# Routing and experts of one kernel: order of the places, source of the scatters, and loads of the first experts' weights

## The edit

- `place_of`, the last step of a tile's place, stands ahead of DVE's wait for the down products and the update of x, not behind.
- The scatters read the token numbers from the constant table; the copies to `token_of` and their semaphores are gone.
- The stage buffers of the experts' weights lie over `ratio0` and the first BitNet weight, which now live to the end. SP loads gate and up of experts 0 and 1 in the fused stage behind the stores of tile 13, and their down weights behind those of tile 14.
- The routing weights are stored ahead of the reading back of the lists.
- The transfers that zero the spare rows of the output are issued at the start of the fused stage.
- In the experts block ACT begins with a one-element Silu; gate and up of expert 0 are prepared, then the rows of tile 0, then down of expert 0. The preparation of expert 1 moves into the steps of tiles 0 and 1.
- ACT's wait before the last tile's copy is written by the running tile number.

```diff
@@ bitnet_route, sync
                 sp.wait_ge(mixed, done(i + 1))
                 sp.dma_start(S["rows"][i * P:(i + 1) * P, 0:C], S["ratio"][1][:, i, :]).then_inc(stored, 16)
+                if i == TILES - 3:
+                    sp.wait_ge(q_done, done(TILES))
+                    for e in range(AHEAD):
+                        load_gate_up(sp, A, S, e)
+                if i == TILES - 2:
+                    sp.wait_ge(gate_done, done(TILES * NCH))
+                    for e in range(AHEAD):
+                        load_down(sp, A, S, e)
+            sp.wait_ge(stored, 16 * TILES)
+            sp.wait_ge(weighed, 1)
+            sp.dma_start(S["rows"][0:TOKENS, C:ROW].rearrange("(n p) e -> p n e", p=P), weight).then_inc(weight_out, 16)
             for s in scattered:
                 sp.wait_ge(s, 64 * (TILES // 2))
             sp.dma_start(S["list"][:, 0:E * JT], S["lists"].rearrange("(p a) b -> p (a b)", p=P)).then_inc(listed, 16)
-            sp.wait_ge(stored, 16 * TILES)
-            sp.wait_ge(weighed, 1)
-            sp.dma_start(S["rows"][0:TOKENS, C:ROW].rearrange("(n p) e -> p n e", p=P), weight).then_inc(weight_out, 16)
@@ bitnet_route, gpsimd
             nc.gpsimd.iota(S["list"][:], pattern=[[0, E * JT + 1]], base=TOKENS, channel_multiplier=1).then_inc(blank, 1)
+            for n in range(XS):
+                here = slice(n * (P // XS), (n + 1) * (P // XS))
+                nc.gpsimd.dma_start(S["out"][TOKENS:TOKENS + P, :][here, :].rearrange("p (a c) -> p a c", a=4),
+                                    S["zrow"][here, 0:P].unsqueeze(1).to_broadcast([P // XS, 4, P]).bitcast(F32)).then_inc(S["added"][n], 16)
...
-                def name_tokens():
-                    r, half = i - SCATTER_LAG, ii - SCATTER_LAG // 2
-                    if r >= 2:
-                        pool.wait_ge(scattered[par], half * 64)
-                    nc.gpsimd.tensor_copy(token[par][:], S["token"][:, r:r + 1]).then_inc(named, 1)
-                    pool.wait_ge(named, done(r + 1))
-                    pool.wait_ge(placed, done(r + 1))
-                    pool.sem_inc(named_ready, 1)
+                r = i - SCATTER_LAG
                 def scatter(k):
                     nc.gpsimd.indirect_dma_start(S["lists"], bass.IndirectOffsetOnAxis(place[par][:, k:k + 1], 0),
-                                                 token[par][:], None, bounds_check=P * 512 - 1).then_inc(scattered[par], 16)
+                                                 S["token"][:, r:r + 1], None, bounds_check=P * 512 - 1).then_inc(scattered[par], 16)
                 if on.scatter:
-                    name_tokens()
+                    pool.wait_ge(placed, done(r + 1))
@@ bitnet_route, vector
+                if on.route_back:
+                    place_of()
                 if on.back:
                     dve.wait_ge(down_done, done(j + 1))
                     nc.vector.scalar_tensor_tensor(out=col(S["x"], j), in0=ps_y[:], scalar=bs[:, 1 - par, 7:8],
                                                    in1=col(S["x"], j), op0=ALU.mult, op1=ALU.add).then_inc(x_done, 1)
-                if on.route_back:
-                    place_of()
@@ experts, sync
             for e in range(E):
-                load_gate_up(e)
+                if e >= STAGES:
+                    sp.wait_ge(up_low, done(e - STAGES + 1))
+                if e >= AHEAD:
+                    load_gate_up(sp, A, S, e)
                 if e:
                     gate_up_landed(e - 1)
-                load_down(e)
+                if e >= STAGES:
+                    sp.wait_ge(d_low, done(e - STAGES + 1))
+                if e >= AHEAD:
+                    load_down(sp, A, S, e)
@@ experts, gpsimd
-            for n in range(XS):
-                here = slice(n * (P // XS), (n + 1) * (P // XS))
-                nc.gpsimd.dma_start(S["out"][TOKENS:TOKENS + P, :][here, :].rearrange("p (a c) -> p a c", a=4),
-                                    S["zrow"][here, 0:P].unsqueeze(1).to_broadcast([P // XS, 4, P]).bitcast(F32)).then_inc(added[n], 16)
@@ experts, scalar (vector alike, with prepare_low and rows_low)
                     nc.scalar.activation(sg[:, par, :], ps_g[par][:], ACT.Silu).then_inc(silu_done, 1)
+                    if isinstance(t, int) and t < 2:
+                        for part in ((GATE, UP), (DOWN,))[t]:
+                            prepare_high(1, part, 0)
...
-                    act.wait_ge(added[(n - 1) % XS], (four + (n - 1) // XS) * 16 + 16)
-                    nc.scalar.activation(y[:, (n - 1) % XS, :], ps_y[1 - par][:], ACT.Copy).then_inc(y_done, 1)
-            for part in (GATE, UP, DOWN):
-                prepare_high(0, part, 0)
+                    if mid:
+                        act.wait_ge(added[(n - 1) % XS], (four + (n - 1) // XS) * 16 + 16)
+                        to_row = y[:, (n - 1) % XS, :]
+                    else:
+                        act.wait_ge(added[1], four * 16 + 16)
+                        act.wait_ge(added[3], four * 16)
+                        to_row = y[:, bass.ds((t + XS - 1) % XS, 1), :].rearrange("p a c -> p (a c)")
+                    nc.scalar.activation(to_row, ps_y[1 - par][:], ACT.Copy).then_inc(y_done, 1)
+            nc.scalar.activation(sg[:, 0, 0:1], S["ones"][:, 0:1], ACT.Silu)
+            prepare_high(0, GATE, 0)
+            prepare_high(0, UP, 0)
             rows_high(0, 0)
-            for part in (GATE, UP, DOWN):
-                prepare_high(1, part, 0)
+            prepare_high(0, DOWN, 0)
```

More of the change, by code:

```diff
@@ L51 @@
 JT = TOKENS // P
+SLOTS = 3
+STAGES = 3
+AHEAD = 2
+REST = LARGE - P
+XS = 4
 LEAD = 4
@@ L565, in _, with stage_buffers, sems, rows @@
                 ratio_of(u)
+def stage_buffers(ctx, nc, S):
+    def sems(name, n):
+        return [ctx.enter_context(nc.semaphore(f"{name}{i}")) for i in range(n)]
+    S["gate_up_in"] = sems("e_gate_up_in", STAGES)
+    S["down_in"] = sems("e_down_in", STAGES)
+    S["small_gate_up_in"] = sems("e_small_gate_up_in", 2)
+    S["small_down_in"] = sems("e_small_down_in", 2)
+    S["added"] = sems("e_added", XS)
+    flat = S["ratio0"][:].rearrange("p a c -> p (a c)")
+    size = [STAGES * 2 * CT * LARGE, 2 * 2 * CT * SMALL, 2 * C]
+    assert sum(size) <= TILES * C and STAGES * 2 * C * 2 <= CT * INNER
+    at = [sum(size[:k]) for k in range(4)]
+    S["st_gu"] = flat[:, at[0]:at[1]].rearrange("p (s w k n) -> p s w k n", s=STAGES, w=2, k=CT)
+    S["st_sgu"] = flat[:, at[1]:at[2]].rearrange("p (s w k n) -> p s w k n", s=2, w=2, k=CT)
+    S["st_sd"] = flat[:, at[2]:at[3]].rearrange("p (s c) -> p s c", s=2)
+    S["st_d"] = (S["wT"][0][:].rearrange("p k n -> p (k n)")[:, 0:STAGES * 2 * C * 2].bitcast(F32)
+                 .rearrange("p (s h c) -> p s h c", s=STAGES, h=2))
+def load_gate_up(sp, A, S, e):
+    def rows(ap, i):
+        return ap[i].rearrange("(k p) n -> p k n", p=P)
+    st, pair = e % STAGES, e // 2
+    if e % 2 == 0:
+        for n, name in enumerate(("L1_ffn_cWg", "L1_ffn_cWu")):
+            sp.dma_start(S["st_sgu"][:, pair % 2, n, :, :], rows(A[name], pair)).then_inc(S["small_gate_up_in"][pair % 2], 16)
+    for n, name in enumerate(("L1_ffn_Wg", "L1_ffn_Wu")):
+        sp.dma_start(S["st_gu"][:, st, n, :, :], rows(A[name], e)).then_inc(S["gate_up_in"][st], 16)
+def load_down(sp, A, S, e):
+    st, pair = e % STAGES, e // 2
+    if e % 2 == 0:
+        sp.dma_start(S["st_sd"][:, pair % 2, :], A["L1_ffn_cWd"][pair]).then_inc(S["small_down_in"][pair % 2], 16)
+    sp.dma_start(S["st_d"][:, st, 0, :], A["L1_ffn_Wd"][e, 0:P, :]).then_inc(S["down_in"][st], 16)
+    for half in range(2):
+        sp.dma_start(S["st_d"][half * REST:half * REST + REST, st, 1, :], A["L1_ffn_Wd"][e, P:LARGE, :]).then_inc(S["down_in"][st], 16)
 def bitnet_route(nc, A, S):
@@ L647, in bitnet_route @@
         place = [sb(f"place{i}", [P, K], U32) for i in range(2)]
-        token = [sb(f"token_of{i}", [P, 1], U32) for i in range(2)]
         total = sb("chosen_sum", [P, TILES], F32)
@@ L684, in bitnet_route @@
         cleared = sem("r_before_cleared")
-        named = sem("r_token_named")
-        named_ready = sem("r_token_ready")
         stored = sem("r_stored")
@@ L947, in _ @@
         def _(pool):
-            for s in (hp_done, r_done, named):
+            for s in (hp_done, r_done):
                 pool.sem_inc(s, LEAD)
             nc.gpsimd.iota(S["list"][:], pattern=[[0, E * JT + 1]], base=TOKENS, channel_multiplier=1).then_inc(blank, 1)
+            for n in range(XS):
+                here = slice(n * (P // XS), (n + 1) * (P // XS))
+                nc.gpsimd.dma_start(S["out"][TOKENS:TOKENS + P, :][here, :].rearrange("p (a c) -> p a c", a=4),
+                                    S["zrow"][here, 0:P].unsqueeze(1).to_broadcast([P // XS, 4, P]).bitcast(F32)).then_inc(S["added"][n], 16)
             pool.wait_ge(zeroed, 16)
@@ L1249, in sem @@
             return ctx.enter_context(nc.semaphore(name))
[L1251 to L1254, removed]
```

(22 more changed lines are left out.)

## The computation

```python
# B, T, C = 4, 512, 512: 2048 tokens of 512 values; per layer, x = x + ffn(cond(x))
x = x + L0_ffn(L0_cond(x, side, side, w, u, cond))       # BitNet gate/up/down, 2048 inner
x = x + L1_ffn(L1_cond(x, side, side, w, u, cond))       # 32 experts, top 4

def L1_ffn(x, gate_w, Wg, Wu, Wd, cWg, cWu, cWd):
    logits = x @ gate_w.T                                 # 2048 x 32
    rw = softmax(logits)
    _, sel = top_k(sigmoid(logits), 4)
    w = take_along_axis(rw, sel); w = w / w.sum(-1)
    # per expert e: a = silu(x @ Wg[e]) * (x @ Wu[e]) * w;  out += a @ Wd[e]      (192 wide)
    # per chunk of two experts: the same with cWg, cWu, cWd (128 wide), times 0.05
```

## The kernel as it stood

| what | value |
|---|---|
| median of three runs | 1125.05 us (1124.84 to 1125.29) |
| profiled execution | 1123.7 us, span 1122.0 us |
| mean granted TensorE clock | 0.956 |
| PE busy | 934.3 us, 83% |
| PE weight loads busy | 763.4 us, 68% |
| DVE busy | 767.9 us, 68% |
| ACT busy | 690.7 us, 62% |
| POOL busy | 628.0 us, 56% |

### Profiler output for the unedited kernel

How to read it: one execution, slowest core, us unless ns; L and a number is a source line. 1 busy time by engine, 2 the same in 40 slices (tenths; PEclk the granted TensorE clock), 3 DMA queues, 4 the chain that set the end, 5 groups by cost and what they waited for, 6 DMA issues and landing times.

```text
span 1122.0 us, 27070 instructions
## 1 busy us (share of the span) xinstructions
PE 934.3 (83%) x5991; PEld 763.4 (68%) x6017; DVE 767.9 (68%) x1597; ACT 690.7 (62%) x1196; POOL 628.0 (56%) x660
## 2 busy tenths in 40 slices
PE   4988788928999999841999999998998979998893
PEld 4988688914455555431888788887887868787683
DVE  6999799828899999963634746455556376555741
ACT  4988688958888888732634646454555365455631
POOL 3789799825477777754354445444444534444431
PEclk9999899969999999965999999999999999999997
DMA  6354423040111101118965775859576568767542
GB/s 207 134 192 149 161 87 142 31 169 11 39 39 38 39 30 39 39 39 223 286 139 128 181 174 113 218 121 232 117 179 175 120 165 222 183 151 197 118 63 28
DMA packets 107492, 143.51 MB, mean 128 GB/s; under 512 B 14848, under 2 KB 64896, under 8 KB 107296
## 3 DMA queue, kind: packets, MB, share of 16 engines
q1 hardware_dynamic: 87248, 98.88, 28.0%
q0 software_dynamic: 20176, 43.84, 20.6%
HBM read 112.22 MB, written 30.46 MB: 127 GB/s over the span
## 4 chain that ended last, share of the span: by engine, by line
PE 41%; issue 6%; DVEq 2%; DVE 2%; SPq 1%; DMA 1%; ACT 1%; ACTq 0%; POOL 0%; POOLq 0%
PE ps_e_gate L1486 4%; PE ps_rows_T L1477 4%; PE ps_e_gate L1488 4%; PE ps_e_gate L1487 4%; PE ps_e_out L1486 4%; PE ps_e_up L1486 4%; PE ps_e_up L1487 4%; PE ps_e_up L1488 4%; PE ps_e_out L1488 3%; PE ps_e_out L1487 3%; PE ps_hidden_T L1513 2%; PE ps_e_out L1490 2%; PE ps_e_out L1491 1%; DVEq L1312 1%; DMA e_stage_down<-in_L_ffn_Wd 1%
## 5 line engine op out<-in xcount | busy, mean ns | idle before, releaser
L1438 POOL DMA_INDIRECT out<-s_x,e_target x80 | 132.0, 1649 | 226.6 <-issue 160.0
L1422 POOL DMA_INDIRECT s_x<-rows,e_index x81 | 92.2, 1138 | 74.9 <-POOL e_index L1419 70.9
L1580 ACT ACTIVATE s_x<-ps_e_out 128x512 f32<-128x512 f32 x80 | 47.3, 591 | 114.5 <-PE ps_e_out L1491 113.5
L1486 PE MATMUL ps_e_gate<-e_gate_up_high,e_rows_T_high 128*128 x320 | 113.6, 355 | 0.0
L973 POOL DMA_INDIRECT lists<-token_of,place x64 | 78.2, 1222 | 49.8 <-DVE place L1108 34.1
L960 POOL TENSOR_TENSOR hidden_ln<-hidden,s_ln 128x512 f32<-128x512 f32 x64 | 83.6, 1318 | 39.9 <-DVE hidden L1040 24.3
L1599 DVE TENSOR_TENSOR e_gate_up_low<-e_stage_gate_up,e_gate_up_high (+1 forms) x64 | 61.4, 960 | 58.6 <-ACT e_gate_up_high L1551 34.9
L1488 PE MATMUL ps_e_gate<-e_gate_up_high,e_rows_T_low 128*128 x320 | 99.6, 311 | 0.0
L1487 PE MATMUL ps_e_gate<-e_gate_up_low,e_rows_T_high 128*128 x320 | 99.6, 311 | 0.0
L1486 PE MATMUL ps_e_up<-e_gate_up_high,e_rows_T_high 128*128 x320 | 99.4, 311 | 0.0
L1487 PE MATMUL ps_e_up<-e_gate_up_low,e_rows_T_high 128*128 x320 | 99.1, 310 | 0.0
(11 more groups left out here) (217 smaller groups left out, 3124.8 us busy)
## 6 DMA issues: line engine op xcount, KB each, us to landing
e_stage_gate_up<-in_L_ffn_Wg SPq DMA_DIRECT2D x32, 384.0 KB, 6.3
e_stage_gate_up<-in_L_ffn_Wu SPq DMA_DIRECT2D x32, 384.0 KB, 7.4
s_x<-in_gate_T SPq DMA_DIRECT2D x16, 512.0 KB, 5.2
s_x<-in_up_T SPq DMA_DIRECT2D x16, 512.0 KB, 5.0
s_x<-in_down_T SPq DMA_DIRECT2D x16, 512.0 KB, 4.8
e_stage_down<-in_L_ffn_Wd SPq DMA_DIRECT2D x32, 256.0 KB, 5.1
e_stage_down<-in_L_ffn_Wd SPq DMA_DIRECT2D x64, 128.0 KB, 5.7
key<-in_side_T SPq DMA_DIRECT2D x16, 256.0 KB, 5.2
```

The source lines that it names most:

```text
L1422: nc.gpsimd.indirect_dma_start(x[:, n, :], None, S["rows"], bass.IndirectOffsetOnAxis(idx[:, n:n + 1], 0), bounds_check=TOKENS + P - 1).th ...
L1438: nc.gpsimd.indirect_dma_start(S["out"], bass.IndirectOffsetOnAxis(to[:, n:n + 1], 0), y[:, n, :], None, bounds_check=TOKENS + P - 1, oob_ ...
L1486: nc.tensor.matmul(out, lhs_hi[:, at], rhs_hi(k), start=(k == 0), stop=False)
```

## Expected

DVE was taken to bound the fused stage, PE the experts, and a single chain the stretch between. Gains of 3.3 + 6 + 1.5 made about 11 us, so 1114 us, range 1109 to 1119.5 us.

## On the chip

The kernel now needs 1.2% more time.

| | before | after |
|---|---|---|
| median on the chip | 1125.04 us (1124.84 to 1125.29, 4 runs) | 1138.64 us (1136.54 to 1140.26, 4 runs) |
| ratio after to before | | 1.012, 95% interval 1.0102 to 1.0137 |
| profiled execution, span | 1123.7 us, 1122.0 us | 1138.89 us, 1137.2 us |
| last update of x | 488.36 us | 507.80 us |
| first expert product | 529.96 us | 544.85 us |

The kernel became 13.6 us slower. The two spans differ by 15.2 us, and the last two lines split that: the part up to the last update of x got 19.4 us longer, the join from there to the first product fell from 41.6 to 37.05 us (4.55 us won), and the rest was 592.0 and 592.35 us (0.3 us lost).

The account below looks back on a forecast made before the run.

Parts of the forecast that it names:

- What the join loses comes off the end: Between last update of x (488.4 us) and first expert product (530.0 us): time saved in this single chain shortens the kernel.
- the case in which it changes: Fused stage: its 16 steps each 0.9 us longer, 14 us lost, about 1128 us; chance of slower 0.03.
- scatters that start earlier: Fused stage, bound by DVE: earlier scatters move POOL's work against it, 0.9 us a step; chance of slower 0.03.
- End of the fused stage's block 3.3 us earlier: First piece, last scatters and reading back: last scatter 3 us earlier, routing weights stored ahead, block end about 3.3 us earlier.
- First gather free of 2.3 us of zeroing: Second piece, start of the experts: zeroing transfers ahead of the first gather are gone, 2.3 us won.
- First gather lands 2 us sooner because fewer loads run: Second piece, first gather: it meets only the loads of expert 2, estimated at 2 us less.
- Transposed rows split at once, 1.7 us less from the rows to the first product: Second piece, rows at PE to first product: turn 1.1, high and low 1.3, so 1.7 us less than 4.3.
- 1.5 us behind the first product: Third piece, directly behind the first product: PE's lower busy share and expert 1's preparation moved earlier, about 1.5 us won.
- The terms of the join: Last update of x to first product: block end 3.3 us earlier, plus 6 us together for first gather and preparation.

## Review

### Why the prediction was wrong

The forecast was 1114 us, 11 us faster, and the kernel took 1138.64 us. The main cause is one order in the fused stage: computing a tile's place ahead of the update of x starts GpSimd's scatters, and with them its multiplications, earlier against VectorE, and they then hold up VectorE at two small instructions, the cast of the expert numbers and the one-hot, where it has no slack (a hold: the instruction takes over a microsecond longer than at its best, and ends as GpSimd's multiplication ends). Steps went from 14.44 to 16.43 us, 19.4 us up to the last x. With that order alone put back and the rest of the change kept, the steps were 14.46 us and the kernel took 1122.4 us; with that order alone added to the kernel before it took 1135.8 us (1124.9 us for the kernel before beside both).

Point by point, where the join is the stretch from the last update of x to the first expert product:

- What the join loses comes off the end: right for the join itself, what it won showed in the spans (4.55 us). But the prediction treated the stage in front as unchanged and gave the case in which it changes a chance of 3%. This is the step that failed. The prediction did name the way, scatters that start earlier and move GpSimd's work against a VectorE that bounds the stage, with 0.9 us a step; measured were 2.0 us a step in the middle of the stage. The evidence for a higher chance lay in the trace before: VectorE busy in 98.05 of 100 us, and two of its small instructions (`before` and `place_f`) at 1.40 and 0.61 us for work that takes 0.19 and 0.16 us in the last steps, where GpSimd no longer multiplies.
- That the cause is GpSimd's moment and not VectorE's order was shown by holding the scatters back to the update of x while the place stayed ahead: steps of 14.48 us, 1124.0 us.
- This agrees with what the Trainium skill states in "SBUF — State Buffer", section "Who interferes with whom": VectorE's second pair of SBUF ports is GpSimd's only one, locked for a whole instruction; a cast can enter the modes that use it, and an instruction with two SBUF inputs meets in it a GpSimd instruction that reads SBUF, while a reduction never does. In this case's traces the instructions held were just of that sort (the cast, and with two SBUF inputs the one-hot, the gate operation, `before` and `place_f`), and the reductions over 512 values that ran beside the multiplications kept their 0.67 to 0.69 us. No run changed the ports that an instruction uses, so the ports themselves are not shown.
- The two new holds cost their whole length, 1.36 + 1.17 = 2.5 us a step. The two that they replaced had cost little: 0.46 us at `place_f`, and 1.22 us at `before`, where VectorE otherwise waits 1.11 us for ACT, so 0.1 us. That leaves 1.9 of the 1.99 us.
- End of the fused stage's block 3.3 us earlier: 2.4 us measured. The routing weights were ready only 18.1 us behind the last x, 0.5 us behind the landing of the last scatter, so the reading back of the lists, now queued behind their store, left 1.0 us later than it could.
- First gather free of 2.3 us of zeroing: right, 4.95 to 2.65 us from the first load to the gather.
- First gather lands 2 us sooner because fewer loads run: wrong in sign, 8.6 us for 7.45. Loads that were done early let the next ones, of expert 2, start around the moment of the gather. With those held until the gather had landed, in the kernel with the place put back, it took 3.5 us for 7.6.
- Transposed rows split at once, 1.7 us less from the rows to the first product: 0.9 us (4.3 to 3.4 us). The prediction counted 1.1 us of turning and 1.3 us of splitting, which would leave 1.9 of the 4.3, and not the 0.7 us in which PE turns the rows of the second tile ahead of the first product (544.11 to 544.85 us).
- 1.5 us behind the first product: 0.3 us lost. In the changed kernel the page gives gate products a wait of 2.1 us for VectorE's preparation, which before was 0.0: PE reached the gate weights of expert 1 in the second step, and their preparation had been moved into the first.

The terms of the join thus came to 4.55 us for 9.3 forecast. So the forecast was too high even without the loss in the stage: with the place put back the whole change was worth 2.5 us by the medians. With the loads of expert 2 held behind the first gather as well, the kernel took 1118.3 us, beside 1124.06 for the kernel before.

### What to carry to other kernels

Where an engine is near 100% busy, look first for small instructions with durations far above their own best: they tell who is held, and by what. If there are any, treat every change of the neighbour's start as a change of the stage. The cheap cure here was to tie the neighbour's start to a fixed point of the step (a wait more, not less). Ask of a hold not only how long it is but whether it lies where the engine would wait anyhow. And when loads are moved out of the way of a critical transfer, hold back those that move up behind them.

### What the runs showed of the hardware

- A hold goes by GpSimd's moment to a tenth of a microsecond. In the changed kernel GpSimd's second scatter mostly started 0.04 us ahead of a VectorE instruction of 1.2 us and took 1.38 us, and the steps were 16.43 us; with the place's order alone it mostly started 0.05 or 0.06 us behind it and took 2.04 us, and the steps were 15.28 us.
- Two GpSimd multiplications of 256 columns back to back held a waiting VectorE cast through both, 1.67 us; it did not get in between. The one-hot behind the next pair was held through both in five steps (1.58 or 1.59 us) and through the first alone in four (0.91 us).
- VectorE's record can start first and the instruction still be the one held. The gate operation's began at 432.71 us, GpSimd's multiplication at 432.96, and it took 2.08 us for 0.68; a cast that takes 0.18 us at its best began 0.22 us ahead of a multiplication and took 1.54 us. So the starts in the records do not tell who gets held, the ends do.
- A gather of 128 rows took 3.5 us from its issue to its first use with the weight loads held back, and 7.6 us beside the loads of one expert.
